# A graph network with mixture-of-experts rounds: groups taken in teams of four, gates applied on ScalarE after the second product

## The chip, the cores and the metric

The kernel runs on one core of a Trainium2 chip. The metric is the device time of one execution in microseconds (us). Engines are named as the profile names them: PE (TensorE), DVE (VectorE), ACT (ScalarE), POOL (GpSimd), SP (SyncE).

## What is computed

A graph of 6250 nodes and 106,250 edges (sources and targets; each node has one self edge among them). The first model has three rounds, each for all nodes:

```python
for l in range(3):
    agg = segment_sum(h[src], dst) / deg                    # h: 6250 x 256
    logits = concat([h, agg]) @ router_W[l] + router_b[l]   # 8 experts
    vals, idx = top_k(logits, 2); gates = softmax(vals)     # dense: gate_dense
    weak = relu(einsum(agg, weak_W[l]) + weak_b[l])         # 4 experts, 256 -> 256
    sh = relu(einsum(agg, strong_W1[l]) + strong_b1[l])     # 4 experts, 256 -> 512
    strong = einsum(sh, strong_W2[l]) + strong_b2[l]        # 512 -> 256
    moe = einsum('ne,neh->nh', gate_dense, concat([weak, strong]))
    h = h + sigmoid(h @ conf_W[l] + conf_b[l]) * moe
```

Then `x = layernorm(x + h @ W_out + b_out)`, a graph attention model of two layers (4 heads, then 1) on the same edges, and a second residual with layernorm.

## The kernel before

Nodes are sorted by their number of edges and dealt into 49 groups of 128 (one node per partition), `GROUPS`. A group's edges lie in slots: one slot holds one neighbour row for each of the 128 nodes. All groups together use 798 slots a round, 800 with filling. Degrees differ, so a group has 8 to 34 slots, 16.3 on average.

**Start** (to about 500 us). SP loads parameters. POOL builds constants and splits the weak experts' biases into three bf16 parts in rows 0, 32 and 64 of `wk_parts` (lines 420 to 429). DVE makes 104 pairs of one-hot tiles (lines 577 and 579) for counting degrees, and PE counts and computes the first `h` beside it. Then everything follows in a row: ranks, `meta_tab`, the edge runs, the slot table.

**Three hidden rounds.** POOL gathers slot after slot: one indirect DMA a slot brings 128 rows of 256 floats into `ring` (32 slots, 8 units of 4; function `hidden_rows`, issue at line 492). At the third slot of unit u it waits until `ring_free` (8 to begin with) is u + 2, and until the unit before has landed; then it counts `arrived` up. DVE's `aggregate(r, g)` adds the units of a group into `wide` (line 746 the first, line 750 the next, each `ring_free` + 1), cuts the shared last unit (752), folds (756 to 763) and writes `agg` (766). PE transposes `h` and `agg` (`operands`), computes the router, the strong experts' first product (`strong_first`, line 1347, weights stationary, 128 columns), broadcasts the gates over partitions (1376), computes the weak experts (1367) and the second product (`second`, line 1388). ACT evicts: ReLU of the first product (1115), of the weak experts scaled by their gates (1127), copies, exp. DVE multiplies the strong experts' hidden tile by the broadcast gates (780), sums the weak experts (784 to 789), chooses two experts (`choose`, 802 to 822) and adds the second product from PSUM into `h_res` (796, `h_done`). The order on each engine is written by hand, software-pipelined by one group: DVE's step is `aggregate(g)`, `gate_experts(g - 2)`, `choose(g - 1)`, `add_strong(g - 3)`.

**Between rounds** POOL stores the new rows of all groups into the next table as their `h_done` comes (line 542). SP waits for the round's last second product (`w2_ready`), loads 5 MB of weights for the next round and then, in the same queue, the first stage of slot numbers (`stage`, line 372), for which POOL waits. After the third round POOL gathers `x` in sorted order into `x_res` (line 535), ACT's `state` and PE's `project` compute `h @ W_out`, and DVE adds it (`residual`, line 882).

**Two attention rounds** follow, gathered by POOL in the same way (`gat_tab`), to the end.

## Time and profile before

| | us |
|---|---|
| time, median of 3 runs | 6552.2 (6545.29 to 6553.95) |
| the profiled execution | 6548.17 |
| its span, first to last instruction | 6546.6 |
| busy: POOL | 4559.5 (70%) |
| busy: DVE | 4363.5 (67%) |
| busy: PE | 3643.4 (56%) |
| busy: ACT | 1359.4 (21%) |
| mean granted TensorE clock | 0.767 of full |

The page divides the span into 40 slices of 164 us: hidden rounds fill slices 4 to 25, attention the rest. Durations in the rows below are in ns where a row gives a mean or min/median/max, in us elsewhere; times of a timeline row are counted from the start of the span. PE splits an f32 product into two records. POOL's gathers are counted busy while it writes their descriptors; the data lands later.

### The profile page before, as it was taken

What the parts mean: (1) busy time and instruction counts of PE and PEld (TensorE: products, weight loads), DVE (VectorE), ACT (ScalarE), POOL (GpSimd) and SP (SyncE); (2) the same over time, 40 slices, a digit from 0 to 9 for tenths busy, and PEclk for the clock granted to TensorE, in tenths of its full rate; (3) what the DMA queues carried; (4) which work ended last, traced back from release to release, by engine and by line L of the source; (5) the groups of instructions that cost most, each with busy time, mean ns of one, the idle gap of its engine ahead of it and who ended that gap; (6) DMA issues with size and microseconds to landing.
All of it is one profiled execution on the core that took longest, in us unless ns stands there. A gap on an engine that the chain in (4) does not pass through costs nothing. (4 is left out here: it accounts for less than half of the span.)

```text
span 6546.6 us, 88635 instructions
## 1 busy us (share of the span) xinstructions
PE 3643.4 (56%) x21088; PEld 2943.1 (45%) x21235; DVE 4363.5 (67%) x9898; ACT 1359.4 (21%) x4843; POOL 4559.5 (70%) x4476
## 2 busy tenths in 40 slices
PE   6407798999698999969898999820000000000000
PEld 3306687877576777857687877610000000000000
DVE  8515666766466666646666766367888857788885
ACT  1102233333232333313232333310000000000000
POOL 2267777777777777767777777277777777767766
PEclk9758899999899999989899999555555555555555
DMA  1023333333333333333333332022222222222221
GB/s 50 17 77 105 95 92 96 93 92 90 123 95 95 92 91 96 88 119 98 97 91 91 96 89 80 13 53 55 54 54 55 53 55 52 55 52 53 54 51 46
DMA packets 245848, 491.26 MB, mean 75 GB/s; under 512 B 113302, under 2 KB 129881, under 8 KB 245673
## 3 DMA queue, kind: packets, MB, share of 16 engines
q0 software_dynamic: 182864, 460.49, 26.1%
q1 hardware_dynamic: 62940, 30.26, 1.7%
q8 instruction: 19, 0.31, 0.0%
q14 instruction: 25, 0.20, 0.0%
HBM read 459.39 MB, written 31.05 MB: 75 GB/s over the span
## 5 line engine op out<-in xcount | busy, mean ns | idle before, releaser
L492 POOL DMA_INDIRECT ring<-hidden_tab,stage x2400 | 2561.2, 1067 | 875.5 <-issue 591.2
L492 POOL DMA_INDIRECT ring<-gat_tab,stage x1600 | 1510.7, 944 | 585.2 <-issue 463.5
L1388 PE MATMUL ps_moe<-wbuf,strong 128*128 128x256 f32 x4704 | 1054.6, 382 | 0.0
L1388 PEld LDWEIGHTS ps_moe<-wbuf,strong 128*128 128x128 f32 x4704 | 881.9, 190 | 162.4 <-issue 48.8
L750 DVE TENSOR_TENSOR x_res<-x_res,ring 128x1024 f32<-128x1024 f32 x450 | 551.3, 1225 | 264.7 <-POOLq L506 142.8
L961 DVE TENSOR_REDUCE gacc<-strong 128x132 f32<-128x1188 f32 x296 | 666.4, 2251 | 7.2
L1347 PE MATMUL ps_w1a<-agg_t,wbuf 128*128 128x128 f32 x4704 | 606.0, 285 | 0.0
L1347 PE MATMUL ps_w1b<-agg_t,wbuf 128*128 128x128 f32 x4704 | 582.7, 278 | 0.0
L1347 PEld LDWEIGHTS ps_w1a<-agg_t,wbuf 128*128 128x128 f32 x4704 | 581.4, 201 | 0.2
L1347 PEld LDWEIGHTS ps_w1b<-agg_t,wbuf 128*128 128x128 f32 x4704 | 559.9, 195 | 0.0
L1223 ACT ACTIVATE ps_gate<-shifted 128x36 f32<-128x36 f32 x296 | 60.4, 204 | 1733.1 <-DVEq L947 1681.3
L1470 PE MATMUL ps_weak_a<-gat_w,x_t 128*128 128x136 f32 x148 | 60.7, 514 | 629.9 <-ACT x_t L1193 629.9
L1115 ACT ACTIVATE strong<-ps_w1a,b_t 128x128 f32<-128x128 f32 x1176 | 335.3, 367 | 291.8 <-PE ps_w1a L1347 291.7
L746 DVE TENSOR_TENSOR x_res<-ring,x_res 128x1024 f32<-128x1024 f32 x147 | 180.6, 1228 | 306.3 <-issue 178.1
L780 DVE TENSOR_TENSOR strong<-strong,ps_gate 128x512 f32<-128x512 f32 x588 | 363.4, 679 | 30.2 <-PE ps_gate L1376 30.2
L1115 ACT ACTIVATE strong<-ps_w1b,b_t 128x128 f32<-128x128 f32 x1176 | 335.2, 367 | 198.1 <-PE ps_w1b L1347 198.1
L955 DVE TENSOR_TENSOR strong<-ring,ps_gate 128x1056 f32<-128x1056 f32 x296 | 370.2, 1251 | 0.0
L1470 PEld LDWEIGHTS ps_weak_a<-gat_w,x_t 128*128 128x128 f32 x148 | 37.0, 311 | 648.5 <-ACT x_t L1193 644.4
L1096 ACT ACTIVATE h_t<-ps_tr 128x256 f32<-128x256 f32 x147 | 56.4, 383 | 1263.4 <-PE ps_tr L1324 1263.4
L1367 PE MATMUL ps_weak_a<-wbuf,agg_t 128*128 128x512 f32 x588 | 280.0, 599 | 8.2 <-issue 0.7
L1367 PE MATMUL ps_weak_b<-wbuf,agg_t 128*128 128x512 f32 x588 | 276.3, 592 | 0.0
L752 DVE TENSOR_TENSOR x_res<-ring,before_cut 128x1024 f32 (+1 forms) x147 | 179.2, 1219 | 106.4 <-POOLq L506 90.3
(292 smaller groups left out, 5669.4 us busy)
## 6 DMA issues: line engine op xcount, KB each, us to landing
ring<-hidden_tab,stage POOLq DMA_INDIRECT x2400
ring<-gat_tab,stage POOLq DMA_INDIRECT x1600, 2.5
hidden_tab<-h_res SPq DMA_DIRECT2D x49, 128.0 KB, 1.7
wbuf<-in_L_gnn_strong_W SPq DMA_DIRECT2D x6, 1024.0 KB
wbuf<-in_L_gnn_strong_W SPq DMA_DIRECT2D x12, 512.0 KB
stage<-slot_tab SPq DMA_DIRECT2D x250, 8.0 KB, 1.7
wbuf<-in_L_gnn_weak_W SPq DMA_DIRECT2D x6, 512.0 KB
slot_tab<-wbuf SPq DMA_DIRECT2D x1, 1584.0 KB, 6.2
```

Source lines behind the costliest of these rows:

```text
L492: return pool.indirect_dma_start(out=ring[:, b, 0:width], out_offset=None, in_=table, in_offset=bass.IndirectOffsetOnAxis(ap=stage[:, b * ...
L746: nc.vector.tensor_tensor(wide, rows(first), cut_rows, ALU.subtract).then_inc(ring_free, 1)
L750: nc.vector.tensor_tensor(wide, wide, rows(q), ALU.add).then_inc(ring_free, 1)
L752: nc.vector.tensor_tensor(cut_rows.rearrange("p (s n) -> p s n", n=H), ring[:, bass.ds((last % UNITS) * SLOTS, SLOTS), :], before_cut[:, b ...
L780: nc.vector.tensor_tensor(strong[odd][:, s, :, :], strong[odd][:, s, :, :], ps_gate[:, s * P:(s + 1) * P].unsqueeze(1).to_broadcast([P, 4, ...
L955: last = nc.vector.tensor_tensor(terms[:, 0:GSLOTS, :, :], rows_of(unit)[:, :, 0:HEADS * HC].rearrange("p s (h c) -> p s h c", c=HC), p[:, ...
L961: nc.vector.tensor_reduce(gacc[:].rearrange("p h c -> p (h c)"), terms[:].rearrange("p s h c -> p (h c) s"), AX.X, ALU.add)
L1115: last = nc.scalar.activation(strong[odd][:, s, c, :], ps_w1[s % 2][:, c * P:(c + 1) * P], ACT.Relu, bias=b1_t[:, j:j + 1])
L1347: last = mm(ps_w1[s % 2][:, c * P:(c + 1) * P], w1_w[:, k, s, c * P:(c + 1) * P], agg_t[odd][:, k * P:(k + 1) * P], start=k == 0, stop=k == 1)
L1367: last = mm(ps_weak[j][:], agg_t[odd][:, k * P:(k + 1) * P], wk_w[:, k, j * 512:(j + 1) * 512], start=False, stop=k == 1)
L1388: last = mm(ps_moe[:, 0:H], strong[odd][:, s, c, :], w2_w[:, c, s, :], start=False, stop=s == NS - 1 and c == 3)
L1470: mm(ps_weak[odd][:, 0:P + 2 * HEADS], x1_t[odd][:], gat_w[k][:], start=True, stop=True).then_inc(row_ready, 1)
```

## The change

All MoE work of a hidden round is done for teams of four groups (12 teams and the 49th group alone) instead of single groups.

- DVE aggregates two groups in a row, then does gating work of the team before, then aggregates two more. `agg`, `h_cur` and two `scaled` tiles are now 128 x 1024, placed in the room of `x_res`.
- PE transposes four groups at once, and computes router and first product with 512 columns. The logits come out transposed and are turned back (`turn_logits`). Second product: one expert at a time, for four groups, each into its own half bank of PSUM, with its bias added by a bf16 product with `odd_rows`.
- Gates are no longer broadcast and multiplied before the second product. ACT copies the second product out of PSUM scaled by the gate (`scale_strong`), and DVE adds the copy, 128 x 1024 in SBUF, into `h_res` (`add_strong`), four times a team.
- Choosing is batched over four groups (`rank_experts`, `weigh_experts`).
- The strong experts' second biases are split into three bf16 parts too, on POOL at the start, before the weak ones, and SP copies them beside the weak ones. The 4 KB load of them in each round goes.
- POOL's gather of `x` goes to the ring's room; it and the stores wait for teams' semaphores. ACT's `state` waits for all of `h_done`.

The core of the diff:

```diff
+TEAM = 4
+TEAMS = GROUPS // TEAM
+BATCHES = TEAMS + 1
...
+        bias_s = wbuf[:, d_at:d_at + LAYERS * NS * H]
...
+        room_x = [x_flat[:, i * TEAM * H:(i + 1) * TEAM * H] for i in range(6)]
+        wide, cut_rows = room_x[0], room_x[1]
+        agg4, h_cur4, scaled_a, scaled_b = (t.rearrange("p (j n) -> p j n", n=H) for t in room_x[2:6])
+        scaled = [scaled_a, scaled_b]
+        x_ring = ring[:].rearrange("p a n -> p (a n)")[:, 0:GROUPS * IN].rearrange("p (g n) -> p g n", n=IN)
...
+        strong = [sb(f"strong{i}", [P, 4, TEAM * P]) for i in range(2)]
...
+                par(bias_s[row:row + 1, :], strong_b2.rearrange("(a l) e n -> a (l e n)", a=1))
...
+            sp.wait_ge(s_parts, 1)
+            for row in PART_ROWS:
+                sp.dma_start(wk_parts[row + 1:row + 2, :, :].rearrange("p l n -> p (l n)"), strong_parts[row:row + 1, :]).then_inc(s_strong_parts, 16)
...
-                        sp.wait_ge(w2_ready, r * GROUPS)
+                        sp.wait_ge(w2_ready, r * BATCHES * 2 * NS)
...
-            parts = wk_parts[:].rearrange("p l n -> p (l n)")
-            for nth, row in enumerate(PART_ROWS):
-                nc.gpsimd.tensor_copy(parts[row:row + 1, :], bias_f[row:row + 1, :])
-                for _ in range(nth):
-                    pool.drain()
-                    nc.gpsimd.tensor_tensor(bias_f[row:row + 1, :], bias_f[row:row + 1, :], parts[row:row + 1, :], ALU.subtract)
-                    pool.drain()
-                    nc.gpsimd.tensor_copy(parts[row:row + 1, :], bias_f[row:row + 1, :])
-            pool.drain()
+            weak_parts = wk_parts[:].rearrange("p l n -> p (l n)")
+            for rest, parts in ((bias_s, strong_parts), (bias_f, weak_parts)):
+                for nth, row in enumerate(PART_ROWS):
+                    nc.gpsimd.tensor_copy(parts[row:row + 1, :], rest[row:row + 1, :])
+                    for _ in range(nth):
+                        pool.drain()
+                        nc.gpsimd.tensor_tensor(rest[row:row + 1, :], rest[row:row + 1, :], parts[row:row + 1, :], ALU.subtract)
+                        pool.drain()
+                        nc.gpsimd.tensor_copy(parts[row:row + 1, :], rest[row:row + 1, :])
+                if parts is strong_parts:
+                    pool.drain().then_inc(s_parts, 1)
+            pool.drain().then_inc(s_parts, 1)
...
-                    pool.wait_ge(agg_ready, LAYERS * GROUPS)
+                    pool.wait_ge(agg_ready, LAYERS * BATCHES)
                     for g in range(GROUPS):
-                        pool.indirect_dma_start(out=x_res[:, g, :], out_offset=None, in_=x,
+                        pool.indirect_dma_start(out=x_ring[:, g, :], out_offset=None, in_=x,
...
-                        pool.wait_ge(h_done, r * GROUPS + g + 1)
+                        pool.wait_ge(h_done, r * BATCHES + g // TEAM + 1)
...
+            dve.wait_ge(s_parts, 2)
...
-                w(dve, opT_ready, n)
-                nc.vector.tensor_scalar(agg[:], part[:], rdeg[:, bass.ds(g, 1)], None, ALU.mult).then_inc(agg_ready, 1)
+                if j == 0:
+                    w(dve, tr_ready, n * 4)
+                return nc.vector.tensor_scalar(agg4[:, j, :], part[:], rdeg[:, bass.ds(g, 1)], None, ALU.mult)
...
-            def gate_experts(r, g, odd):
-                n = g + r * GROUPS
-                dve.wait_ge(bcast_ready, n + 1)
-                for s in range(NS):
-                    dve.wait_ge(relu_ready, n * NS + (s + 1))
-                    nc.vector.tensor_tensor(strong[odd][:, s, :, :], strong[odd][:, s, :, :],
...
+            def add_strong(r, q, s, size):
+                n = q + r * BATCHES
+                dve.drain()
+                dve.wait_ge(mo_copied, n * 2 * NS + (2 * s + 2))
+                hq = team_of(q, size)
+                last = nc.vector.tensor_tensor(hq, hq, scaled[s % 2][:, 0:size, :], ALU.add).then_inc(mo_added, 1)
+                if s == NS - 1:
+                    dve.drain().then_inc(h_done, 1)
+            def add_weak(r, q, j, size):
...
+                dve.wait_ge(weak_copied, n * 8 + (2 * j + 2 if size == TEAM else 8))
...
-                nc.vector.tensor_tensor(hg, hg, ps_moe[:, 0:H], ALU.add).then_inc(h_done, 1)
...
+            def rank_experts(r, q, size):
+                nc.vector.tensor_scalar(ex_in[:, 0:size, 1], logit[:, 0:size, NE], -1.0, None, ALU.mult)
+                for j in range(size):
+                    nc.vector.max(top[:, j, :], logit[:, j, 0:NE])
+                dve.drain()
+                for j in range(size):
+                    nc.vector.max_index(top_at[:, j, :], top[:, j, :], logit[:, j, 0:NE])
+                nc.vector.tensor_tensor(ex_in[:, 0:size, 0], top[:, 0:size, 1], top[:, 0:size, 0], ALU.subtract)
                 dve.drain().then_inc(top_ready, 1)
+                nc.vector.tensor_copy(top_f[:, 0:size, :], top_at[:, 0:size, 0:2])
...
+            def weigh_experts(r, q, size):
+                dve.wait_ge(exp_ready, n + 1)
...
-                def step(g, odd):
-                    aggregate(r, g)
-                    gate_experts(r, g - 2, odd)
-                    choose(r, g - 1)
-                    add_strong(r, g - 3)
...
+                def step(q, size, after, tail=True):
+                    def gather_next(j):
+                        if j < after:
+                            done = aggregate(r, q + 1, j)
+                            if j == after - 1:
+                                done.then_inc(agg_ready, 1)
+                    gather_next(0)
+                    gather_next(1)
+                    if tail:
+                        add_strong(r, q - 1, NS - 1, TEAM)
+                    rank_experts(r, q, size)
+                    weigh_experts(r, q, size)
+                    add_weak(r, q, 0, size)
+                    for s in range(1, NS):
+                        if s == 2:
+                            gather_next(2)
+                            gather_next(3)
+                        add_strong(r, q, s - 1, size)
+                        if s < size:
+                            dve.drain()
+                            add_weak(r, q, s, size)
+                for j in range(TEAM):
+                    done = aggregate(r, 0, j)
+                done.then_inc(agg_ready, 1)
+                step(0, TEAM, TEAM, False)
+                with dve.Fori(1, TEAMS - 1) as q:
+                    step(q, TEAM, TEAM)
+                step(TEAMS - 1, TEAM, 1)
+                step(TEAMS, 1, 0)
+                add_strong(r, TEAMS, NS - 1, 1)
                 fill_up(r)
...
+                    nc.vector.tensor_tensor(xg, ps_weak[k][:, 0:IN], x_ring[:, bass.ds(g + k, 1), :].rearrange("p a n -> p (a n)"), ALU.add).then_inc(z_ready, 1)
...
+            def scale_strong(r, q, size, s):
+                n = q + r * BATCHES
+                w(act, mo_added, n * NS + (s - 1))
+                for j in range(size):
+                    if j % 2 == 0:
+                        act.wait_ge(w2_ready, n * 2 * NS + (2 * s + j // 2 + 1))
+                    last = nc.scalar.activation(scaled[s % 2][:, j, :], ps_mo[j // 2][:, j % 2 * H:(j % 2 + 1) * H], ACT.Copy, scale=gates[:, j, NW + s:NW + s + 1])
+                    if j % 2 or size == 1:
+                        last.then_inc(mo_copied, 2 if size == 1 else 1)
...
+                def step(q, size, after, tail=True):
+                    if tail:
+                        scale_strong(r, q - 1, TEAM, NS - 1)
+                    for half in (2, 3):
+                        take_t(r, q, size, half)
+                    logits_t(r, q, size)
+                    relu(r, q, size, 0)
+                    logits(r, q, size)
+                    relu(r, q, size, 1)
+                    gate_exp(r, q, size)
+                    weak_relu(r, q, size, 0)
+                    scale_strong(r, q, size, 0)
+                    relu(r, q, size, 2)
+                    if size > 1:
+                        weak_relu(r, q, size, 1)
+                    scale_strong(r, q, size, 1)
+                    if after:
+                        take_h(r, q + 1, after)
+                    relu(r, q, size, 3)
+                    for half in range(2 if after else 0):
+                        take_t(r, q + 1, after, half)
+                    if size > 1:
+                        weak_relu(r, q, size, 2)
+                    scale_strong(r, q, size, 2)
+                    if size > 1:
+                        weak_relu(r, q, size, 3)
...
-                act.wait_ge(h_done, g + (LAYERS - 1) * GROUPS + 1)
+                act.wait_ge(h_done, LAYERS * BATCHES)
...
+            def strong_first(r, q, size, s):
+                n = q + r * BATCHES
+                for c in range(4):
+                    w(pe, relu_ready, n * 16 + (s * 4 + c - 1))
+                    for k in range(2):
+                        last = mm(ps_w1[c % 2][:, 0:size * P], w1_w[:, k, s, c * P:(c + 1) * P], agg_team_t[:, k, 0:size * P], start=k == 0, stop=k == 1)
+                    last.then_inc(w1_ready, 1)
...
+            def second(r, q, size, s):
+                n = q + r * BATCHES
+                pe.wait_ge(relu_ready, n * 16 + (s * 4 + 4))
+                for j in range(size):
+                    if j % 2 == 0:
+                        w(pe, mo_copied, n * 2 * NS + (2 * s + j // 2 - 1 if size == TEAM else 2 * s))
+                    o = ps_mo[j // 2][:, j % 2 * H:(j % 2 + 1) * H]
+                    mm(o, odd_rows[:], wk_parts[:, r, s * H:(s + 1) * H], start=True, stop=False)
                     for c in range(4):
+                        last = mm(o, strong[s % 2][:, c, j * P:(j + 1) * P], w2_w[:, c, s, :], start=False, stop=c == 3)
+                    if j % 2 or size == 1:
+                        last.then_inc(w2_ready, 2 if size == 1 else 1)
...
+                def step(q, size, after, tail=True):
+                    if tail:
+                        second(r, q - 1, TEAM, NS - 1)
+                    turn_agg(r, q, size)
+                    router(r, q, size)
+                    strong_first(r, q, size, 0)
+                    turn_logits(r, q, size)
+                    weak_experts(r, q, size, 0)
+                    for s in range(1, NS):
+                        strong_first(r, q, size, s)
+                        if s == NS - 1 and after:
+                            turn_h(r, q + 1, after)
+                        second(r, q, size, s - 1)
+                        if s < size:
+                            weak_experts(r, q, size, s)
+                turn_h(r, 0, TEAM)
                 pe.wait_ge(s_wts, 16 * WT_DMAS * (r + 1))
-                operands(r, 0)
-                router(r, 0, 0)
-                strong_first(r, 0, 0, range(NS))
-                weak_experts(r, 0, 0)
-                operands(r, 1)
-                router(r, 1, 1)
-                broadcast(r, 0)
-                gates_transposed(r, 0, True)
-                strong_first(r, 1, 1, range(NS))
-                operands(r, 2)
-                router(r, 2, 0)
-                broadcast(r, 1)
-                gates_transposed(r, 1, True)
-                weak_experts(r, 1, 1)
-                second(r, 0, 0, True)
-                with pe.Fori(0, (GROUPS - 3) // 2) as i:
-                    step(i * 2 + 3, 1)
-                    step(i * 2 + 4, 0)
-                strong_first(r, GROUPS - 1, 0, range(NS))
-                broadcast(r, GROUPS - 1)
-                gates_transposed(r, GROUPS - 1, False)
-                weak_experts(r, GROUPS - 1, 0)
-                second(r, GROUPS - 2, 1, True)
-                second(r, GROUPS - 1, 0, False)
+                step(0, TEAM, TEAM, False)
+                with pe.Fori(1, TEAMS - 1) as q:
+                    step(q, TEAM, TEAM)
+                step(TEAMS - 1, TEAM, 1)
+                step(TEAMS, 1, 0)
+                second(r, TEAMS, 1, NS - 1)
...
```

## Rows read from the trace of the kernel before

**Rows 1.** Groups of instructions: count, busy us, mean ns; min/median/max and first, last start.

```profile
L492 POOL DMA_INDIRECT ring<-hidden_tab,stage x2400 | 2561.2, 1067 | 875.5 <-issue 591.2
...
L492 POOL DMA_INDIRECT ring<-hidden_tab,stage x2400: 940/946/1992, 500.1 to 4042.1; - x185
...
L750 DVE TENSOR_TENSOR x_res<-x_res,ring 128x1024 f32<-128x1024 f32 x450 | 551.3, 1225 | 264.7 <-POOLq L506 142.8
L780 DVE TENSOR_TENSOR strong<-strong,ps_gate 128x512 f32<-128x512 f32 x588 | 363.4, 679 | 30.2 <-PE ps_gate L1376 30.2
```

**Rows 2.** Waits of POOL, 500 to 1630 us: us in total, times, longest.

```profile
POOL ring L492 <- issue: 197.5, 640, 1.0
...
POOL ring L492 <- DVE x_res L746: 29.2, 7, 5.5
```

**Rows 3.** Timeline, 920 to 945 us, POOL and DVE: start, us, instruction.

```profile
930.29 1.23 DVE L746 TENSOR_TENSOR x_res<-ring,x_res 128x1024 f32<-128x1024 f32 x1 [1.27 <-issue]
...
933.63 1.22 DVE L750 TENSOR_TENSOR x_res<-x_res,ring 128x1024 f32<-128x1024 f32 x1 [0.43 <-issue]
...
934.32 1.35 POOL L492 DMA_INDIRECT ring<-hidden_tab,stage  x1 [0.30 <-issue]
```

**Rows 4.** Timeline of PE, 1000 to 1036 us.

```profile
1001.08 7.17 PE L1388 MATMUL ps_moe<-wbuf,strong 128*128 128x256 f32 x32
...
1020.39 1.88 PE L1367 MATMUL ps_weak_b<-wbuf,agg_t 128*128 128x512 f32 x4
...
1022.82 7.17 PE L1388 MATMUL ps_moe<-wbuf,strong 128*128 128x256 f32 x32
...
1032.06 1.95 PE L1347 MATMUL ps_w1b<-agg_t,wbuf 128*128 128x128 f32 x16
...
1033.85 1.95 PE L1347 MATMUL ps_w1a<-agg_t,wbuf 128*128 128x128 f32 x16
```

**Rows 5.** Timeline of the first round's end, 1600 to 1710 us, by engine.

```profile
1625.53 0.95 POOL L492 DMA_INDIRECT ring<-hidden_tab,stage  x1 [0.31 <-issue]
...
1707.68 0.97 POOL L492 DMA_INDIRECT ring<-hidden_tab,stage  x1 [14.63 <-DMA stage<-slot_tab]
...
1604.79 0.35 DVE L766 TENSOR_SCALAR agg<-part,rdeg 128x256 f32<-128x256 f32 x1 [0.17 <-issue]
...
1609.17 0.15 DVE L802 TENSOR_SCALAR ex_in<-logit 128x1 f32<-128x1 f32 x1
...
1612.05 0.17 DVE L822 TENSOR_TENSOR gates<-gate_ab 128x8 f32<-128x8 f32 x1
...
1634.29 0.35 DVE L766 TENSOR_SCALAR agg<-part,rdeg 128x256 f32<-128x256 f32 x1 [0.17 <-issue]
...
1679.85 7.17 PE L1388 MATMUL ps_moe<-wbuf,strong 128*128 128x256 f32 x32
...
1687.06 0.39 SPq L359 DMA_DIRECT2D wbuf<-in_L_gnn_weak_W  x1
```

**Rows 6.** Instructions of line 1127 on ACT.

```profile
L1127 ACT ACTIVATE weak<-ps_weak_a,gates x294: 448/467/475, 544.2 to 4087.9; 128x256 f32<-128x256 f32 x147
```

**Rows 7.** Timeline of DVE after the third round, 4100 to 4125 us.

```profile
4103.66 0.42 DVE L796 TENSOR_TENSOR h_res<-h_res,ps_moe 128x256 f32<-128x256 f32 x1 [7.95 <-PE ps_moe L1388]
...
4121.89 0.29 DVE L882 TENSOR_TENSOR x_res<-ps_weak_a,x_res 128x128 f32 x1 [9.83 <-DMA x_res<-in_x,perm]
```

**Rows 8.** Timeline of the start, 0 to 80 us; all instructions of line 577.

```profile
30.34 5.51 POOL L423 CAST wk_parts<-wbuf 1x3072 bf16<-1x3072 f32 x2 [23.10 <-DMA gat_a<-in_L_gnn_a_dst]
...
65.70 2.89 POOL L428 CAST wk_parts<-wbuf 1x3072 bf16<-1x3072 f32 x1
...
36.72 6.35 DVE L577 TENSOR_TENSOR strong<-iota_b,ring 128x1024 bf16<-128x1024 bf16 x1 [23.30 <-PE ps_sum L1266]
...
70.08 1.21 DVE L577 TENSOR_TENSOR strong<-iota_b,ring 128x1024 bf16<-128x1024 bf16 x1
...
L577 DVE TENSOR_TENSOR strong<-iota_b,ring x104: 1209/1215/6354, 10.1 to 231.0; 128x1024 bf16<-128x1024 bf16 x104
```

## What the change does to the time, forecast

> **What bounds it now.** I read the page's engine shares first, then the costliest groups by line, then POOL's waits over one round, then timelines. The shares (table above) name no single engine: POOL 70%, DVE 67%, PE 56% are means over stages. The groups do: the 2400 indirect gathers of the three hidden rounds take 2561.2 us of POOL, 1067 ns each [rows 1], and the waits of the first round show 640 gaps of 0.31 us "issue" between them, with only 29.2 us, in 7 places, in which POOL waited for VectorE to free the ring [rows 2]. The median gather takes 946 ns, 940 at the least [rows 1], so a round of 800 costs 800 x (0.945 + 0.305) = 1000 us at the least; (1067 - 945) ns x 2400 / 3 = 98 us a round are gathers that lasted longer, and 29 us are a full ring: 1127 us. The first round's first gather starts at 500.1 [rows 1], its last at 1625.53 [rows 5], the same 1125. **POOL's descriptor stream is the bound of a round; PE and VectorE are close behind it, but behind.** A step of PE for one group takes 21.7 us (second product at 1001.08, the next at 1022.82 [rows 4]); the group's 16.3 gathers take POOL 23.
>
> Why gathers stretch: the gather at 934.32 started while the add of 933.63 ran (to 934.85) and ended at 935.67, 0.82 us after that add's end [rows 3]. So a gather that starts under a VectorE operation on two SBUF tensors waits for its end. The adds of the ring (one first add for each of the 147 groups, 450 later ones [rows 1], 199 a round) make most of the 98 us, about 0.34 us each in a run of adds and 0.45 for one at a random moment; those with a PSUM operand (lines 780 and 796) I see stretch nothing.
>
> Between rounds POOL isn't the bound. The last gather starts at 1625.53, PE's last product ends at 1679.85 + 7.17 = 1687.02, SP, which waits for it, issues the next weights at 1687.06, and the stage load behind them lets POOL go on at 1707.68 [rows 5]: 61.5 us of PE's tail and 20.6 us of weights and stage. The 49 table stores (62 us) hide in that.
>
> **Part by part.** *PE.* First products with 512 columns instead of 128: now 16 records of 128 columns in 1.79 us (start to start); 4 records of 512 columns take 1.88 with their drain, 1.72 without [rows 4]. So 6.9 us per team and expert against 4 x 1.79 = 7.2. Second product unchanged at 7.2 per team and expert, +0.2 for the bias; weak experts 3.7 a group (1.88 x 2, less drain, plus bias) [rows 4]. The broadcast of gates goes (about 1 us a group), the router is batched. A team: 4 x 6.9 + 4 x 7.4 + 4 x 3.7 + 7 for transposes and router = 79 us, 20 a group, against 4 x 21.7. This gain lies beside POOL's 16.3 x 1.38 x 4 = 90 us a team: worth nothing but the full-ring waits. In the single last group it is small change.
>
> *VectorE.* It loses the gating product, 588 x 0.679 us [rows 1], and three of four choose chains, 3.05 us each [rows 5]; ACT takes the gating as scaled copies, 0.47 us each [rows 6], 16 a team, with ample room. It gains four adds of 128x1024 a team (`add_strong`), 1.22 us like those of the ring, **each on two SBUF tensors**. 12 teams + 1 give some 50 a round. Price on POOL: not below nothing, since no operation of this class is removed; 0.3 us each (run of adds) to 0.6 (1.22 squared over twice the gather's 1.25 pitch), I take 0.45, as it stands among other work: +23 us a round, 15 to 31. Two groups in a row also mean that VectorE catches up with POOL oftener and then meets a gather just issued: about 20 more adds a round at +0.2, +4.
>
> *The full ring.* Before, 29 us a round. After, the longest pause in freeing units is between a team's second and third aggregation. From the arrival of the unit in which the second group ends: 5.0 us to its `agg` (now line 752 to 766, ending 1634.64, 9.1 after the last gather's start, of which 4 are landing [rows 5]); add_strong 1.4; ranking 1.9 and weighing 2.5 (3.05 now for one group [rows 5]): gates at +10.8. Then add_weak(1), which is behind ACT's weak 0 (1.0), PE's weak group (3.7) and first product of expert 2 (6.9), ACT's ReLU and weak 1 (2.4), and its own 1.8: +15.8. Then 1.27 issue and 1.23 for the first add [rows 3]: 29 us, 31 if two handovers are slow. By the semaphores POOL may do 24 gathers in that time, 24 x (1.25 to 1.35) = 30 to 32 us. So it just fits; teams whose exp comes late (short ones) stall some us. I take 8 us a round, 0 to 36. The round: 1000 + 98 + 27 + 8 = 1133 against 1127, +6; three rounds +18 (ends: -14 x 3 and +42 x 3).
>
> *Behind each round.* Team 11 (groups 44 to 47) is ready when group 47 is, at 1605.1 now [rows 5], 20 us before the last gather R. Its ranking stands behind the aggregation of group 48 (R + 9.1) and add_strong: gates at R + 15. Then on PE three weak groups, two first products and three second ones: 3 x 3.7 + 2 x 6.9 + 3 x 7.4 = 47, R + 63; only then group 48 alone, whose chain of transposes, router, ranking, exp and four experts with nothing beside it costs about 22 (now 1634.64 to 1687.02 holds two such groups and a half in 52 us [rows 5]). PE ends at R + 85 to R + 86 against R + 61.5: +24, twice: +48 (36 to 72). SP's weights and stage stay behind it. The stores of groups 44 to 48 wait for h_done of their team but are done by then. In the third round the state stage begins after the last h_done (4103.66 + 0.42 now); its first residual waits 9.83 us for the permuted x [rows 7], which will be there by then: +24 - 10 = +14 (5 to 28).
>
> *The start.* POOL splits a second set of biases into three bf16 parts: the first set took from 30.34 to 68.6, 38.3 us, on one partition. VectorE's one-hots next to it crawl: from 36.72 to 70.08 it did four pairs of them. The 97 pairs from 70.08, the seventh, to the last, which starts at 231.0, come every 1.66 us [rows 8], so four need 6.6: a loss of 27 in 33.4. VectorE runs those one-hots with hardly a gap, and POOL, PE and SP wait for what follows, so the loss is on the path. 38.3 x 27 / 33.4 = 31, plus 2 for three more parameter loads: +33 (28 to 38). SP, too, now waits for that first split before it stores the first table; POOL reads that table only after hundreds of us of sorting, which hides it (about 40 us if it didn't).
>
> **A rule weighed.** The rows say 0.34 to 0.45 us per add. [...]
>
> **Sum** against the profiled execution, 6548.2 us (span 6546.6): 33 + 18 + 48 + 14 = 113, 6661. The median of the three runs is 4 higher than it, so 6665.
>
> **Rivals.** (1) *The pause overflows.* If gates to add_weak(1) take 5 us more than I gave them, every team stalls POOL: 12 x 5 x 3 = 180, 6845. For it: the margin is 1 us, on a chain of six handovers. Against: nothing between the handovers is contended. (2) *The ends are cheaper*, since PE finds team 11 further on, and the start's split half escapes VectorE: start 14, rounds 18, ends 10 + 10 + 9: 6548 + 61 = 6609. For it: all of these depend on order that I inferred. (3) *Not slower*: POOL's stream gets faster, because the freed VectorE meets fewer gathers. Place: the ring adds, 199 x 0.34 = 68 us a round at stake, and 29 of full ring. The ends and the start cost 95; it decides once a round is shorter by 32 us. With no full ring and half of 98 + 27 gone, 29 + 35 = 64 a round: 6552 + 95 - 192 = 6455. Against: as many ring adds, same operands; in no stretch of the trace do they run free of gathers. (4) *PE becomes the bound*: 79 of 90 us used; only if a team took over 95 would it count. I fold it into (1).
>
> **Numbers.** Forecast 0.52, rival 1 with 4 0.20, rival 2 0.18, rival 3 0.10. A measurement here tells about 0.2% from no change. Faster 0.08, same 0.04, slower 0.88. Adding the low ends (start 28, rounds -42, ends 41) gives 6579, the high ends (38, 126, 100) 6816; the range 6590 to 6790 leaves out rival 3 and the far end of rival 1. Both ends lie above the time before.
>
> **What would show it.** In the changed profile: the first hidden gather starts near 533 instead of 500.1, with VectorE's one-hots crawling to about 108; hidden gathers average 1.09 to 1.11 us instead of 1.067; POOL's full-ring waits lie under 20 us a round, at third aggregations; PE waits longer for gates, in one gap a team, with less busy time; from a round's last gather to the next round's first 106 us instead of 82. Wrong if gathers average under 1.05 us, if the ring is full in every team, or if the start doesn't move.

## The result, and the profile after

| | before | after |
|---|---|---|
| time, median of 6 runs, us | 6551.66 | 6629.11 (6623.17 to 6631.9) |
| the profiled execution, its span | 6548.17, 6546.6 | 6626.46, 6624.5 |
| busy POOL, DVE, PE, ACT | 4559.5, 4363.5, 3643.4, 1359.4 | 4595.7, 3978.3, 3379.0, 1259.9 |

The ratio is 1.0119 (95% interval 1.0106 to 1.0132): slower by 77 us. 6665 was forecast, 6590 to 6790 as its range. PE and DVE have 264 and 385 us less to do, and the kernel is slower all the same. The costliest groups by line, and all instructions of two lines (the last two rows: minimum, median and maximum of a duration in ns, first and last start), answer to [rows 1] and [rows 8]:

```profile
L513 POOL DMA_INDIRECT ring<-hidden_tab,stage x2400 | 2557.3, 1066 | 849.4 <-issue 589.2
...
L775 DVE TENSOR_TENSOR x_res<-x_res,ring 128x1024 f32<-128x1024 f32 x450 | 551.2, 1225 | 407.3 <-POOLq L527 295.2
...
L513 POOL DMA_INDIRECT ring<-hidden_tab,stage x2400: 941/947/1998, 539.1 to 4100.7; - x185
...
L598 DVE TENSOR_TENSOR strong<-iota_b,ring x104: 1210/1214/7007, 10.0 to 268.6; 128x1024 bf16<-128x1024 bf16 x104
```

The mean gather is 1066 ns, as it was (1067); 1090 to 1110 was forecast. The first starts at 539.1 instead of 500.1, and the last one-hot at 268.6 instead of 231.0. POOL's waits from 539 to 1655 us answer to [rows 2], the timeline of the first round's end to [rows 5]:

```profile
POOL ring L513 <- issue: 194.1, 629, 1.1
...
POOL ring L513 <- DVE x_res L771: 17.3, 6, 7.6
```

```profile
1632.32 0.35 DVE L792 TENSOR_SCALAR x_res<-part,rdeg 128x256 f32<-128x256 f32 x1
1634.40 0.60 PE L1414 MATMUL ps_tr<-ident,x_res 128*128 128x128 f32 x4
...
1653.13 0.94 POOL L513 DMA_INDIRECT ring<-hidden_tab,stage  x1 [0.30 <-issue]
...
1670.75 1.88 PE L1452 MATMUL ps_weak_a<-wbuf,agg_team_t 128*128 128x512 f32 x4
...
1718.14 0.27 PE L1414 MATMUL ps_tr<-ident,x_res 128*128 128x128 f32 x1
...
1741.36 1.89 PE L1465 MATMUL ps_gate<-wbuf,strong 128*128 128x256 f32 x8
...
1743.28 0.39 SPq L378 DMA_DIRECT2D wbuf<-in_L_gnn_weak_W  x1
...
1744.62 0.96 POOL L563 DMA_INDIRECT hidden_tab<-h_res,perm  x1 [19.10 <-DVEq L811]
...
1761.76 0.98 POOL L513 DMA_INDIRECT ring<-hidden_tab,stage  x1 [16.18 <-DMA stage<-slot_tab]
```

POOL's wait for the ring fell from 29.2 to 17.3 us in this round, and from 88.9 to 53.3 us over the three. PE works from 1639 to 1743 nearly without a gap: team 11's last aggregation ends at 1632.67, its last product at 1718.3, and the single group's products at 1743.25, 90.1 after the last gather's start (61.5 before). From that end to the next gather 18.5 us pass, 20.7 before.

Cutting the span at the first and last gathers of each round, as their starts stand in the timelines, tells where the 78 us are (profiled executions; also for the experiments below, us):

| kernel | first gather | round 1 | to 2 | round 2 | to 3 | round 3 | to attention | mean gather, ns |
|---|---|---|---|---|---|---|---|---|
| before | 500.1 | 1125.5 | 82.1 | 1129.2 | 81.9 | 1123.2 | 258.5 | 1067 |
| after | 539.1 | 1114.0 | 108.6 | 1116.9 | 108.8 | 1113.2 | 278.6 | 1066 |
| a_nosplit | 502.2 | 1115.4 | 106.8 | 1117.3 | 108.7 | 1113.4 | 278.6 | 1067 |
| a_spread | 475.3 | 1116.1 | 108.5 | 1116.8 | 108.6 | 1113.7 | 278.5 | 1066 |
| a_stage | 519.5 | 1122.8 | 99.1 | 1119.5 | 99.0 | 1116.3 | 278.5 | 1067 |
| a_half | 543.8 | 1117.1 | 94.9 | 1116.5 | 95.2 | 1116.7 | 265.1 | 1066 |
| a_add2 | 535.9 | 1125.0 | 108.7 | 1125.8 | 108.8 | 1129.8 | 278.9 | 1074 |
| a_red2 | 533.3 | 1115.9 | 110.2 | 1119.1 | 110.4 | 1118.3 | 282.3 | 1058 |
| a_order | 540.9 | 1090.8 | 105.9 | 1092.9 | 108.3 | 1098.2 | 276.4 | 1059 |
| b_both | 456.2 | 1131.3 | 73.3 | 1132.7 | 74.1 | 1127.0 | 258.9 | 1070 |
| b_shift | 499.4 | 1115.2 | 82.0 | 1116.7 | 81.5 | 1117.9 | 257.8 | 1050 |
| a_best | 464.1 | 1092.4 | 92.1 | 1097.5 | 92.7 | 1099.5 | 276.1 | 1056 |
| b_best | 461.3 | 1120.8 | 69.9 | 1122.6 | 70.1 | 1125.2 | 258.2 | 1053 |

Start +39, three rounds -34, two ends between them +53, the third end +20, attention the rest (-1): 78. Single executions scatter: in the five kernels that do not differ ahead of the first gather (after, a_half, a_add2, a_red2, a_order) it starts between 533.3 and 543.8; rounds in which nothing differs move by up to 4 us, ends by up to 2.

### The profile page after: what moved, and what is told of

It is laid out like the page before. It is cut to its first block and busy times, and to the rows that moved or that the text cites. A ratio compares the mean times of both kernels' runs of the same rounds, so it can differ in the third digit from the quotient of the medians.

```text
span 6624.5 us, 65654 instructions
## 1 busy us (share of the span) xinstructions
PE 3379.0 (51%) x12283; PEld 2031.7 (31%) x12430; DVE 3978.3 (60%) x8320; ACT 1259.9 (19%) x3133; POOL 4595.7 (69%) x4485
## 5 line engine op out<-in xcount | busy, mean ns | idle before, releaser
L513 POOL DMA_INDIRECT ring<-hidden_tab,stage x2400 | 2557.3, 1066 | 849.4 <-issue 589.2
L1442 PE MATMUL ps_w1a<-agg_team_t,wbuf 128*128 128x512 f32 (+1 forms) x1248 | 561.2, 572 | 5.6 <-ACT strong L1176 5.0
L1465 PE MATMUL ps_gate<-wbuf,strong 128*128 128x256 f32 x2400 | 559.9, 379 | 0.0
L1442 PE MATMUL ps_w1b<-agg_team_t,wbuf 128*128 128x512 f32 (+1 forms) x1248 | 556.0, 568 | 0.0
L1465 PE MATMUL ps_moe<-wbuf,strong 128*128 128x256 f32 x2304 | 537.2, 379 | 0.0
L1452 PE MATMUL ps_weak_a<-wbuf,agg_team_t 128*128 128x512 f32 x588 | 314.7, 663 | 347.0 <-ACT weak L1197 336.4
L1465 PEld LDWEIGHTS ps_gate<-wbuf,strong 128*128 128x128 f32 x2400 | 432.6, 190 | 99.7 <-issue 35.8
L1465 PEld LDWEIGHTS ps_moe<-wbuf,strong 128*128 128x128 f32 x2304 | 415.3, 190 | 78.5
L1442 PEld LDWEIGHTS ps_w1a<-agg_team_t,wbuf 128*128 128x128 f32 x1248 | 229.2, 190 | 299.5 <-issue 291.3
L1442 PEld LDWEIGHTS ps_w1b<-agg_team_t,wbuf 128*128 128x128 f32 x1248 | 231.5, 190 | 275.5 <-issue 275.5
L1452 PE MATMUL ps_weak_b<-wbuf,agg_team_t 128*128 128x512 f32 x588 | 279.6, 598 | 0.0
```

The source lines that it names most:

```text
L513: return pool.indirect_dma_start(out=ring[:, b, 0:width], out_offset=None, in_=table, in_offset=bass.IndirectOffsetOnAxis(ap=stage[:, b * ...
L1442: last = mm(ps_w1[c % 2][:, 0:size * P], w1_w[:, k, s, c * P:(c + 1) * P], agg_team_t[:, k, 0:size * P], start=k == 0, stop=k == 1)
L1452: last = mm(ps_weak[x][:], agg_team_t[:, k, j * P:(j + 1) * P], wk_w[:, k, x * 512:(x + 1) * 512], start=False, stop=k == 1)
L1465: last = mm(o, strong[s % 2][:, c, j * P:(j + 1) * P], w2_w[:, c, s, :], start=False, stop=c == 3)
```

## The experiments

Theory after the first look: start and ends as forecast; the rounds' gain must come from gathers that VectorE's other operations no longer stretch. In the run names a_ is an edit of the changed kernel, b_ of the one before. All times given as measured are medians; they are compared through the kernel before as measured with them (the changed kernel is 77 above it). Stretches and waits are those of the one profiled execution of each.

**The start.** a_nosplit leaves out the second split:

```diff
-            for rest, parts in ((bias_s, strong_parts), (bias_f, weak_parts)):
+            pool.drain().then_inc(s_parts, 1)
+            for rest, parts in ((bias_f, weak_parts),):
...
-            for row in PART_ROWS:
-                sp.dma_start(wk_parts[row + 1:row + 2, :, :].rearrange("p l n -> p (l n)"), strong_parts[row:row + 1, :]).then_inc(s_strong_parts, 16)
```

> The changed kernel with the split of the strong experts' second biases left out on GpSimd (its nine operations and the three copies of its parts into the odd rows; so these biases are missing from the product, and nothing else changes; the three extra parameter loads stay). Theory: the extra split is what moved the start, because VectorE's one-hots crawl beside it and are on the path: first hidden gather from 539.1 to 502 to 506, the one-hots' crawl over near 71 to 75 instead of 111, the rest of the kernel as in the changed one, time 6629 - 35 = 6594 (6588 to 6600). Rival: the start's 39 us come from the parameter loads, the two row masks or their waits: first gather at 530 or later, time over 6615.

a_spread splits both sets on 96 partitions:

```diff
+            par(bias_96[:, 0, :], weak_b.rearrange("l e n -> (l e n)").rearrange("(p n) -> p n", p=96))
+            par(bias_96[:, 1, :], strong_b2.rearrange("l e n -> (l e n)").rearrange("(p n) -> p n", p=96))
...
+            for k in range(3):
+                nc.gpsimd.tensor_copy(parts_96[:, k, :, :], bias_96)
+                pool.drain()
+                if k < 2:
+                    nc.gpsimd.tensor_tensor(bias_96, bias_96, parts_96[:, k, :, :], ALU.subtract)
+                    pool.drain()
```

> The changed kernel with both sets of biases loaded as 96 rows of 32 elements and split there by five GpSimd operations of 96x64 elements, the parts then copied into the rows of wk_parts by six DMAs; it computes what the changed kernel computes. Theory (duration of GpSimd's operations on one partition is what slows VectorE, 27 us in 33.4 for each set): two times 27 to 39 go away, first hidden gather near 539 - 39 - 27 = 473 (466 to 478), time 6629 - 66 = 6563 (6553 to 6575). Rival: VectorE's crawl comes from what else runs in the first 110 us, and returns a bound by TensorE's histogram: first gather over 490, time over 6580.

Measured: a_nosplit 6598.76, 43 above the kernel before (ratio 1.0069, 1.0052 to 1.0086), so 34 of the 77 are gone, first gather at 502.2. a_spread 6570.49, 15 above (1.0023, 1.0012 to 1.0035), first gather at 475.3: earlier than in the kernel before, since beside that one's own split VectorE crawls too. (a_spread also has four parameter loads fewer; its split starts 0.7 us earlier by that.) The timelines of POOL and of VectorE from 30 to 60 us, of the changed kernel:

```profile
38.02 5.99 POOL L445 TENSOR_TENSOR wbuf<-wbuf,ring 1x3072 f32<-1x3072 f32 x1
...
38.72 6.37 DVE L598 TENSOR_TENSOR strong<-iota_b,ring 128x1024 bf16<-128x1024 bf16 x1 [25.40 <-PE ps_sum L1347]
...
45.01 3.10 DVE L600 TENSOR_TENSOR strong<-iota_b,ring 128x392 bf16<-128x392 bf16 x1
```

and of a_spread:

```profile
31.99 0.30 POOL L445 TENSOR_TENSOR wbuf<-wbuf,ring 96x64 f32<-96x64 f32 x1
...
37.98 1.23 DVE L595 TENSOR_TENSOR strong<-iota_b,ring 128x1024 bf16<-128x1024 bf16 x1 [24.67 <-PE ps_sum L1344]
...
39.12 0.56 DVE L597 TENSOR_TENSOR strong<-iota_b,ring 128x392 bf16<-128x392 bf16 x1
```

A one-hot takes 6.37 us beside a GpSimd operation of 5.99 us on one partition, and ends 1.08 us after it; without one it takes 1.23. On 96 partitions GpSimd's five operations take 0.23 to 0.30 us each and are over before this one-hot starts. The rivals (the loads, the masks, TensorE as the next bound) fall.

**The ends.** a_stage takes the stage ahead of the weights; a_half halves the last two teams' second products:

```diff
             for r in range(LAYERS + 2):
+                if r:
+                    sp.wait_ge(round_gathered, r)
+                for half in range(2):
+                    sp.dma_start(stage[:, half, :], slot_tab[:, half * RING // 2:(half + 1) * RING // 2])\
+                        .then_inc(staged[half], 16)
                 if r < LAYERS:
                     if r:
                         sp.wait_ge(w2_ready, r * BATCHES * 2 * NS)
...
-                    for c in range(4):
+                    for c in range(4 if full else 2):   # full: teams 0 to 10
```

> The changed kernel with SyncE's two stage loads put ahead of the wait for w2_ready and the eight weight loads in every round. Theory: between the last product of a round and the next round's first gather lie weights and stage in SyncE's queue, and nothing else that long; with the stage already there POOL waits only for its last table store (issued at 1744.6, landed about 1748) instead of until 1761.8: about -13 to -14 at each of two round ends, and -13 to -14 at the start (stage issued at 521 instead of 530.3): -41, time 6588 (6582 to 6596), last gather to next first gather 95 instead of 108.7. Rival 1: the gathers then share the DMA engines with 5 MB of weights and the first gathers get longer, or the first team's product waits for weights: less than half of it, over 6608. Rival 2: SyncE's queue is hidden behind the table stores anyway: no change.

> The changed kernel with half of the second products of the last team of four and of the single last group left out in each round (two of four chunks of the inner dimension, so these groups' strong output is wrong; four records of 128x256 fewer for each group and expert, 0.86 us). Theory: from the last gather on TensorE works without a gap and sets the end of each round: 16 x 0.86 = 13.8 plus 3.4 for the single group go at each of three round ends, -14 to -17 each, time 6629 - 47 = 6582 (6576 to 6592), last gather to next first gather 92 to 95 instead of 108.7. Rival: the tail is a chain of handovers (ranking, exp, scaled copies, adds) with TensorE's products beside it: -3 each at most, over 6618.

Measured: a_stage 6610.42, 55 above (1.0087, 1.0070 to 1.0103), so 22 gone of 41 expected. a_half 6595.63, 40 above (1.0058, 1.0041 to 1.0075): 37 gone of 47; its ends are shorter by 13.7, 13.6 and 13.5. (The execution in the table is the slowest of its four; its start, its three rounds together and its attention are each 5 to 6 us longer.) TensorE's products are the path behind the last gather; that of the 17 us of products left out only 13.6 are gained wasn't followed further. a_stage's ends are shorter by 9.5 and 9.8, and each round's first gathers give 3 to 7 back; its timeline of POOL says why:

```profile
1733.84 0.96 POOL L563 DMA_INDIRECT hidden_tab<-h_res,perm  x1 [19.10 <-DVEq L811]
1741.45 0.97 POOL L513 DMA_INDIRECT ring<-hidden_tab,stage  x1 [6.66 <-DMA hidden_tab<-h_res,perm]
...
1752.09 1.53 POOL L513 DMA_INDIRECT ring<-hidden_tab,stage  x1 [3.39 <-issue]
```

The stage is there, and POOL now waits for its own last store to land, 6.66 us, while SP loads 5 MB of weights; with these loads spaced (a_best, below) no store takes over 3.5 us to land, against 6.6 here. Both theory and rival 1 hold in part: a queue's order was the cost, and half of it turned into contention.

**Operands or time.** After each full-sized `add_strong`:

```diff
                 last = nc.vector.tensor_tensor(hq, hq, scaled[s % 2][:, 0:size, :], ALU.add).then_inc(mo_added, 1)
+                if size == TEAM:
+                    nc.vector.tensor_tensor(wide, agg4_flat, cut_rows, ALU.add)      # a_add2
+                    nc.vector.tensor_reduce(spare, cut_rows, AX.X, ALU.add)          # a_red2, in its place; spare is a column of wide
```

> The changed kernel with one more VectorE add of 128x1024 behind each full-sized add_strong (48 a round): two SBUF operands (the team's aggregates and the cut rows), written to `wide`, which is free there. To be read beside a_red2, which puts an operation of the like length and place with one SBUF operand. Theory (gathers that begin under an add of two SBUF tensors wait for its end, 0.34 to 0.45 us per add): 48 x 0.41 = +20 us a round in longer gathers, +1 to +5 from VectorE's time in the two full-ring pauses, +22 to +25 a round, +70 in all: 6700 (6680 to 6720), the mean hidden gather 1090 ns instead of 1066. Rival (falling into step: more adds only move the later ones against the gathers, as the changed kernel's total stretch is no larger than before's in spite of its 50 new adds a round): the mean gather stays under 1075 ns, time under 6660.

> The changed kernel with one VectorE sum over the row (a reduction of 128x1024 to one column, one SBUF operand, about 1.1 us) behind each full-sized add_strong, in the place of a_add2's add. Theory: VectorE's time beside the ring costs nothing but in the full-ring pauses, and an operation with one SBUF operand stretches no gather: +1 to +5 us a round, 6629 + 10 = 6639 (6629 to 6650), mean hidden gather 1066 ns. Rival (what costs is VectorE's time or any access to SBUF beside the gathers, not the second operand): the same rise as in a_add2.

Measured: a_add2 6669.35, 114 above (1.0172, 1.0155 to 1.0189); a_red2 6643.66, 88 above (1.0133, 1.0116 to 1.0150). The hidden gathers' row of each, a_add2 first:

```profile
L514 POOL DMA_INDIRECT ring<-hidden_tab,stage x2400 | 2578.2, 1074 | 865.1 <-issue 596.2 <-DMA ring<-hidden_tab,stage 135.6 <-DVE x_res L772 73.5
```

```profile
L514 POOL DMA_INDIRECT ring<-hidden_tab,stage x2400 | 2538.6, 1058 | 877.0 <-issue 593.2 <-DMA ring<-hidden_tab,stage 139.8 <-DVE x_res L772 84.6
```

Both operations last 1.21 to 1.22 us at the same place. The pair differs by 39.6 us of gathers, 0.27 us for each of 144: the second SBUF operand is what costs. But a_add2 adds only 21 us to the changed kernel's 2557.3, where some 60 were expected, and a_red2 *takes away* 19. Joining each long gather to the operation that ends 0.82 us before it tells where: the extra add stretched 34 gathers by 34.2 us, the reduction none; in both, the ring's first adds stretch less (40.7 us in the changed kernel, 31.4 and 30.2 here), in a_red2 `add_strong` too (49.4 to 43.9). Time alone, put in at one place, moves what stands behind it against the gathers. The rival of a_add2 had that in kind, but no gain from a reduction; it is the lead to the next run. What VectorE's added time itself costs is the full ring: POOL's wait for it is 73.5 and 84.6 us instead of 53.3.

**Phase.** The trace gives each VectorE operation of a round with the next gather's start. In the kernel before 132 of 138 folds `weak<-weak` (line 784) start 0.2 to 0.4 us ahead of one; joined as above, they stretched 134 gathers by 41.7 us. In the changed kernel most folds (line 818) start 0.9 to 1.1 us ahead; 15 gathers were stretched, by 3.2 us. b_shift puts 0.68 us of work ahead of the fold, and takes nothing away:

```diff
                 dve.wait_ge(weak_copied, n + 1)
                 experts = weak[:].rearrange("p e n -> p (e n)")
+                nc.vector.tensor_reduce(pad[:], wk_parts[:, 0, 0:512], AX.X, ALU.add)
                 nc.vector.tensor_tensor(experts[:, 0:2 * H], experts[:, 0:2 * H], experts[:, 2 * H:4 * H], ALU.add)
```

> The kernel before with one more VectorE operation, a reduction of 128x512 to one column with one SBUF operand (about 0.65 us), ahead of the weak experts' fold (`weak<-weak`) of each group; nothing is taken away. In the kernel before 132 of 138 such folds start 0.2 to 0.4 us ahead of a gather's start and stretch it by 0.31 us, 41.7 us in all; in the changed kernel they start 0.9 to 1.1 us ahead and stretch next to nothing. Theory (an operation of VectorE stands at a fixed offset to POOL's gathers, since its chain is released by an arrival, so what it costs is set by what runs ahead of it): with 0.65 us more ahead of it the fold ends before the next gather starts, the 41 us go, and the mean hidden gather falls from 1067 to about 1050 ns; 6552 - 41 = 6511 (6503 to 6525), although VectorE has 96 us more work. Rival 1 (stretching goes by how much VectorE does with two operands, at any phase): mean gather 1065 ns or more, 6552 or a little above. Rival 2 (what is moved out is replaced by the first add of the next group or the last adds of the chain, moved in): mean gather 1058 or more, 6535 or more.

Measured: 6520.86, 31 *below* the kernel before (0.9955, 0.9938 to 0.9971), with 99.5 us of reductions added (VectorE is busy for 4433.4 us instead of 4363.5). Timelines of one group, before and in b_shift (VectorE's rows first, then POOL's):

```profile
1032.25 0.68 DVE L784 TENSOR_TENSOR weak<-weak 128x512 f32<-128x512 f32 x1
...
1032.54 1.21 POOL L492 DMA_INDIRECT ring<-hidden_tab,stage  x1 [0.30 <-issue]
```

```profile
1027.64 0.67 DVE L785 TENSOR_REDUCE pad<-wk_parts 128x1 f32<-128x512 bf16 x1
1028.24 0.68 DVE L786 TENSOR_TENSOR weak<-weak 128x512 f32<-128x512 f32 x1
...
1027.94 0.95 POOL L493 DMA_INDIRECT ring<-hidden_tab,stage  x1 [0.30 <-issue]
1029.19 1.04 POOL L493 DMA_INDIRECT ring<-hidden_tab,stage  x1 [0.30 <-issue]
```

The gather of 1027.94 starts 0.3 us after the reduction and 0.3 ahead of the fold, and is stretched by neither; that of 1029.19 loses 0.1 to the short add behind the fold. The gather sum falls from 2561.2 to 2520.9, the 40 us forecast, and the full ring takes 9 back (98.3 us over the three rounds against 88.9). Rival 1 falls. The 40 is a net, though: the fold's stretch goes from 41.7 to 1.3, the short add behind it now stretches 133 gathers by 19.9, where it had stretched none, and the ring's adds give that back (first adds 67.3 to 57.5, the others 153.1 to 144.6). Rival 2's replacement did happen, in another line than it named, and that the sum came out as forecast is in part luck.

**Two groups in a row.** a_order has one aggregation at a time:

```diff
                     gather_next(0)
-                    gather_next(1)
...
                     for s in range(1, NS):
-                        if s == 2:
-                            gather_next(2)
-                            gather_next(3)
+                        gather_next(s)
                         add_strong(r, q, s - 1, size)
```

> The changed kernel with one aggregation at a time in VectorE's order: group 0, add_strong of the team before, ranking, weighing, add_weak(0), then group 1, add_strong(0), add_weak(1), group 2, add_strong(1), add_weak(2), group 3, add_strong(2), add_weak(3), instead of two groups in a row twice. Theory: the two places a round in which POOL waits 7.3 us for the ring (slots 310 and 698) come from the chain between a pair's end and the third aggregation, and go: rounds of 1114 become 1097 to 1101; gates come one group earlier in a team, so TensorE's one gap of up to 30 us shrinks, which is worth nothing; the round ends stay: 6629 - 45 = 6584 (6575 to 6600). Rival 1: each aggregation now stands behind an add_weak that waits for TensorE and ScalarE, and the ring fills at other places: rounds 1114 or longer, 6629 or more. Rival 2: the shorter runs of ring adds meet the gathers more often: mean gather over 1075 ns, 6620 to 6640.

Measured: 6563.12, 8 above the kernel before (1.0008, 0.9998 to 1.0017): 70 of the 77 gone, more than expected. The timeline of VectorE and POOL in the changed kernel at one of the two places a round where the ring is full:

```profile
942.66 0.35 DVE L792 TENSOR_SCALAR x_res<-part,rdeg 128x256 f32<-128x256 f32 x1
...
950.51 0.19 DVE L859 TENSOR_TENSOR gates<-gate_ab 128x32 f32<-128x32 f32 x1
...
968.39 0.69 DVE L818 TENSOR_TENSOR weak<-weak 128x512 f32<-128x512 f32 x1 [10.82 <-ACT weak L1197]
...
971.45 1.23 DVE L771 TENSOR_TENSOR x_res<-ring,x_res 128x1024 f32<-128x1024 f32 x1 [1.25 <-issue]
...
973.51 1.55 POOL L513 DMA_INDIRECT ring<-hidden_tab,stage  x1 [7.60 <-DVE x_res L771]
```

and POOL's waits for the same round in a_order:

```profile
POOL ring L513 <- DVE x_res L771: 1.2, 4, 0.3
```

From the arrival in which the second group ends (the cut product starts at 938.05) to the end of the third group's first add 34.6 us pass, 10.82 of them a wait for ScalarE. Worked out in the same way, the pause is 28.3 to 31.0 us in eight of the eleven pairs of round 1, with no full ring; 33.0 in one, with 0.9 us of it (the gap less the 0.30 of every gather); and 34.6 and 34.7 in two, with 7.3 each. Rounds 2 and 3 repeat it at the same slots. In these two the gates come 7.7 us behind the second aggregation, in most others 5.0. Without the pair the full ring is gone (17.3 to 1.2 us) and gathers are shorter by 15 us over the three rounds, since `add_strong` stretches 49 gathers by 13.7 us instead of 93 by 49.4, while first adds take some back (40.7 to 62.2). The fold stays cheap without the pair (26 gathers, 6.6 us). Rival 2 had the mechanism of the first adds right and the sum wrong.

**Both kernels with the costs taken out.** b_both has the spread split and the stage ahead in the kernel before; a_best joins a_order, a_spread and a_stage and spaces the weights; b_best is b_shift and b_both with the same spacing:

```diff
                     for k in range(2):
+                        sp.wait_ge(arrived, bodies * (UNITS * r) + (r + 2 + k))
                         sp.dma_start(wk_w[:, k, :].rearrange("p (e n) -> p e n", e=NW),
...
                     for c in range(4):
+                        if c % 2 == 0:
+                            sp.wait_ge(arrived, bodies * (UNITS * r) + (r + 4 + c // 2))
                         sp.dma_start(w2_w[:, c, :, :],
```

> The kernel before with the weak experts' biases split as 96 rows of 32 elements (and copied into their rows by three DMAs) and with SyncE's two stage loads ahead of the weights in every round. Theory (the same costs sit in the kernel before, one split instead of two): first hidden gather from 500.1 to 473 by the split and about 18 us earlier still by the stage (455), of which 8 come back in round 0 by sharing the DMA engines with the weights; ends -7 to -9 each after the same giving back: 6552 - 27 - 10 - 15 = 6500 (6490 to 6515). Rival: the split's 27 us can't be had, since in this kernel VectorE's one-hots are held by TensorE once the crawl is gone: 6525 or more.

> The changed kernel with the order of a_order (one aggregation at a time), the split of a_spread, the stage loads ahead as in a_stage, and the eight weight loads of each round issued in four pairs, each pair after one more unit of the ring has arrived, so that they lie beside gathers of the first 20 us and not beside the last table store. It computes what the changed kernel computes. Theory (the four add up, the first three as measured against the kernel before: +77.5 - 69.7 - 62.3 - 22.4, and the spacing gives back the 3 to 7 us a round at slots 6 and 10 and 4 us of the last store's landing, -21): 6552 - 98 = 6454 (6440 to 6475). Rival (the weights' traffic delays one gather's landing per pair, so the spacing gives nothing, or the first team's product now waits for weights): 6475 to 6500.

> The kernel before with all that was found and that it can take: the added reduction of b_shift, the spread split and the stage loads ahead of b_both, and the weight loads in four spaced pairs as in a_best. It computes what the kernel before computes. Theory (teams of four bring nothing once the costs beside them are taken out of both kernels: the rounds of both then go at POOL's descriptor pace, and the team's longer end is paid by fewer full-ring waits): 6552 - 31 - 50 - 14 = 6457 (6445 to 6475), within 15 us of a_best's 6464. Rival (the team kernel's shorter rounds, 1092 to 1100 against 1115 to 1118, outweigh its ends, 92 against some 66): 6480 or more.

Measured: b_both 6505.73 (0.9923, 0.9906 to 0.9939), 50 below the kernel before for 52 expected, so that its rival falls; a_best 6463.85 (0.9867, 0.9851 to 0.9884); b_best 6472.22 (0.9873, 0.9857 to 0.9889). Both last ones are faster than either kernel of this case, by 88 and 84 us against the kernel before, and their intervals overlap. a_best's ends are 7 and 6 us shorter than a_stage's (99.1 to 92.1, 99.0 to 92.7), of which a_order alone gives 2.7 and 0.5; between b_both and b_best the spacing gives 3.4 and 4.0. It did not take away the delay of a round's first gathers, as a_best's theory had it, but moved it to slots 10 and 14, some 6 us a round; the whole is 88 for 98 expected. Teams of four have shorter rounds here (1096.5 on the mean against 1122.9) and longer ends (92.4 against 70.0, and 276.1 against 258.2): three times 26.4 less twice 22.4 and 17.9 leaves 16 us, 3 are lost at the start, and attention is 2 longer: 11 between the two profiled executions, 5 between the medians' distances from the kernel before. Which of the two is ahead stays open; the teams of four bring little once the costs beside them are out of both.

## Why the prediction was right, and where not

Direction, range and the chosen case hold; the sum was 35 too high, by errors against each other. Start and ends together came to 112 us for 95 forecast, and the three rounds to -34 for +18, so part of the nearness is luck. R below is, as in the forecast, the start of a round's last gather.

**What bounds it.** Right: TensorE and VectorE lost 650 us of work, and the rounds gave 34, 4 of them in gathers and the rest in POOL's waits (36 less of full ring, 6 more of others); with 99.5 us of work *added* on VectorE b_shift has rounds nearly as short.

**The start, +33, measured +39.** The mechanism is shown by a_nosplit and a_spread. 31 was taken from the first split's ratio; taken out again, the second is worth 36 (538.6 is the mean of the five kernels that have it, against 502.2), 34 by the medians, and the loads and the rest the other 2 or 3, which is within the scatter.

**The rounds, +6 each, measured -11.** This is the step that failed, in the sentence "not below nothing, since no operation of this class is removed" and in the +27 that follow (+23 for `add_strong`, +4 for adds that meet a gather just issued). The `add_strong` of a round did cost 16.5 us (49.4 in all), near the 23 given. But what an operation of VectorE costs POOL hangs on where it falls between two gathers, and VectorE's chain is released by an arrival, so each line keeps its place; no operation was removed, but the fold (41.7 to 3.2 us over three rounds), the first adds (67.3 to 40.7) and the others (153.1 to 139.3) changed theirs for the better, and the cut product (9.3 to 25.1) and the short add (none to 6.4) for the worse. The gathers' sum went from 2561.2 to 2557.3, -1 a round instead of +27. b_shift shows that a place alone is worth that much. The pair of aggregations isn't what moved the fold, which stretches only 6.6 us in a_order, without the pair; which of the team's other edits did wasn't tried. The pair did make the first adds cheaper and `add_strong` dearer (40.7 against 62.2, 49.4 against 13.7). The full ring was forecast to go from 29 to 8 and went to 17.3; the chain was costed well (29 to 31 forecast, 28.3 to 31.0 in eight of eleven pairs), and so was the ring's cover; the teams whose gates come late stall, as forecast, but by 7.3 us in each of two.

**The ends, +24 each, measured +26.7.** TensorE's tail is R + 90.1, not R + 85: the three weak, two first and three second products from 1670.75 to 1718.14 take 47.4 (47 forecast), the single group 25.1 instead of 22, and they begin at R + 17.6, when TensorE is through with its queue, not at the gates (R + 13.6 in the trace, R + 15 forecast). Behind it 2.1 and 1.3 us are saved that the forecast left out: the change drops SP's last weight load, `b_w`, whose issue had 2.13 us before the stage. SP's other issues changed too (the last four weight loads 9.23 to 7.08 us, the stage's two 0.83 to 2.65), so that this is the cause is not shown. a_half shows the tail to be TensorE's, a_stage what stands behind it.

**The third end, +14, measured +20.** TensorE's tail is 28.4 longer, and what stands behind it 8.4 shorter (10 forecast from [rows 7]): the same term, too small.

**The rivals.** (1) The pause overflows: in two teams a round, not in every one; it costs 17 us a round, and a_order takes it away. (2) Neither the start nor the ends were cheaper. (3) The freed VectorE meets fewer gathers: the rounds did get shorter, by 11, a third of the 32 from which it would have decided. But 1 us of the 11 came from the gathers that it names, and the rest from the full ring, its smaller term. (4) TensorE isn't the bound: it waits for the gates in one gap a team, as forecast:

```profile
PE ps_weak_a L1452 <- ACT weak L1197: 336.4, 24, 30.2
```

**The price of an add.** The forecast took 0.45 us for each `add_strong`, between 0.3 and 0.6. Measured are 0.34 in the changed kernel (49.4 over 144), 0.27 in the pair, 0.10 in a_order (13.7 over 144). The sign was right; a price per operation was the wrong tool. The Trainium skill's SBUF — State Buffer, "SBUF: two separate sides", has a lock that VectorE and GpSimd hold for a whole instruction, and counts two SBUF inputs of VectorE only against a GpSimd operation that reads SBUF. GpSimd's long operations at the start agree with it (a one-hot of 6.37 us beside one, 1.23 without). Of descriptor writing its part "Who interferes with whom" says, as an inference, that a `tensor_tensor` operation doesn't hold it up. For the indirect gathers here the measurement says otherwise, and it decides: in a_add2 the added tensor_tensor add with two SBUF operands stretches 34 gathers by 34.2 us, and in a_red2 the reduction in its place stretches none. The gathers read their slot numbers from `stage` in SBUF; whether it is that reading that is held up, no run separates.

## What to carry to other kernels

Where operations of one engine hold up another's, ask of each operation where in the other's beat it falls; an edit ahead of it moves it, and a short pad can be worth more than an operation saved. Before batching work into teams, write down the longest stretch in which the batching engine doesn't free the producer's buffer, and how much of it the buffer covers; and cost the tail that stands behind the last arrival, which grows with the team. Preparation on a single partition is long enough to slow a neighbour: spread it over partitions.

## What the runs showed of the hardware that was not expected

- What stretches a gather runs already when it starts. In b_shift the one of 1027.94 takes 0.95 us though a fold with two SBUF operands begins 0.30 us after its start; the one of 1032.54 before, started 0.29 us into a fold, takes 1.21. It holds throughout: in the changed kernel 286 adds of 128x1024 with two SBUF operands start in the first 0.6 us of a gather; none of these gathers takes over 0.96 us, and the adds themselves take 1.22 to 1.26 us, as they do elsewhere. So neither holds the other then.
- An operation with only one operand in SBUF stretches none: 275 gathers of the kernel before start under a gating product (line 780, second operand in PSUM), 135 of b_shift under the added reduction, and none of them takes over 0.97 us; the 134 that start under a fold take 1.28 at the median.
- A one-operand reduction of 1.21 us put in 144 times made the gathers 19 us shorter in sum (a_red2).
- The last table store takes up to 6.6 us to land while 5 MB of weights load (a_stage), and at most 3.5 with these loads spaced (a_best); the stores' median landing is 2.4 us in both.
